# Softmax inverse sums broadcast through device memory instead of through TensorE

**Profile.** One profiled execution on the slowest core, in us unless ns is written; L12 is line 12 of the kernel. 1 busy time (PEld: TensorE's weight loads), 2 busy tenths in 40 slices (PEclk: granted clock), 3 DMA queues, 4 the chain that ended last, 5 costly groups with the idle time before them and its releaser, 6 DMA issues.

```text
span 222.5 us, 4222 instructions
## 1 busy us (share of the span) xinstructions
PE 207.4 (93%) x1312; PEld 152.1 (68%) x1312; DVE 158.7 (71%) x472; ACT 132.6 (60%) x373; POOL 51.7 (23%) x140
## 2 busy tenths in 40 slices
PE   6996999969799999999999999999999999999950
PEld 2664696869676776868677776867777686777730
DVE  5588989765994867659485766858476775857485
ACT  2614303406976677777776777767676776767400
POOL 6370035020410141123014113301411230101111
PEclk9969999997999999999999999999999999999995
DMA  5859200000327760884498087539617862400003
GB/s 147 220 129 370 106 1 0 0 0 4 82 61 172 210 141 13 179 243 87 87 221 213 8 187 222 112 76 236 173 40 158 231 132 53 88 3 1 1 5 93
DMA packets 22861, 25.07 MB, mean 113 GB/s; under 512 B 4910, under 2 KB 15287, under 8 KB 22839
## 3 DMA queue, kind: packets, MB, share of 16 engines
q1 hardware_dynamic: 22838, 24.80, 44.5%
HBM read 13.26 MB, written 0.52 MB: 62 GB/s over the span
## 4 chain that ended last, share of the span: by engine, by line
PE 84%; DVE 6%; issue 3%; ACT 2%; DMA 2%; POOL 1%; POOLq 0%; DVEq 0%
PE bank L832 63%; PE bank L1013 16%; PE bank L1046 4%; DMA x_sb<-x_dram 2%; PE bank L852 1%; POOL rstd L372 1%; ACT hidden L523 1%; PE bank L924 1%; DVE hidden L604 1%; DVE weightT L634 1%; ACT q_both L498 0%; POOLq L59 0%; ACT q_one L500 0%; DVE x_sb L788 0%; DVE stats L771 0%
## 5 line engine op out<-in xcount | busy, mean ns | idle before, releaser
L752 DVE CUSTOM_DVE_ANT_0 neg_s<-bank,bias_sb,neg_null_now 128x512 f32<-128x512 f32 (+3 forms) x128 | 65.8, 544 | 43.2 <-PE bank L832 43.0
L523 ACT ACTIVATE hidden<-neg_s,neg_max 128x512 f32<-128x512 f32 (+3 forms) x128 | 70.8, 555 | 29.3 <-DVE neg_max L752 29.1
L1013 PE MATMUL bank<-ident,hidden 128*128 128x128 f32 x320 | 48.7, 275 | 0.1
L832 PE MATMUL bank<-k_hi,q_both 128*128 128x512 f32 (+3 forms) x128 | 45.6, 362 | 1.1 <-ACT q_one L500 1.1
L832 PE MATMUL bank<-probsT,v_sb 128*64 128x512 f32 (+3 forms) x256 | 44.6, 451 | 0.0
L1013 PEld LDWEIGHTS bank<-ident,hidden 128*128 128x128 f32 x320 | 36.5, 141 | 2.7 <-issue 0.4
L832 PEld LDWEIGHTS bank<-k_hi,q_both 128*128 128x128 f32 x128 | 24.5, 191 | 19.9 <-DVE neg_max L752 17.6
L832 PE MATMUL bank<-k_lo,q_one 65*128 65x512 f32 (+3 forms) x128 | 37.9, 326 | 0.0
L252 ACT ACTIVATE probsT<-bank 128x512 f32<-128x512 f32 x40 | 23.8, 594 | 18.0 <-PE bank L1013 17.9
L254 DVE COPY probsT<-bank 128x512 f32<-128x512 f32 x40 | 27.4, 685 | 1.4 <-PE bank L1013 1.4
L832 PEld LDWEIGHTS bank<-k_lo,q_one 65*128 65x128 f32 x128 | 24.6, 192 | 1.0 <-issue 0.2
(11 more groups left out here) (150 smaller groups left out, 273.7 us busy)
## 6 DMA issues: line engine op xcount, KB each, us to landing
bias_sb<-fside_16xSxS_dram SPq DMA_DIRECT2D x8, 512.0 KB, 5.3
q_both<-q_hi SPq DMA_DIRECT2D x28, 128.0 KB, 2.4
q_both<-q_lo SPq DMA_DIRECT2D x28, 128.0 KB, 2.4
q_one<-q_hi SPq DMA_DIRECT2D x28, 128.0 KB, 2.4
bias_sb<-fside_16xSxS_dram SPq DMA_DIRECT2D x8, 384.0 KB, 4.5
bias_sb<-fside_16xSxS_dram SPq DMA_DIRECT2D x8, 256.0 KB, 3.6
bias_sb<-fside_16xSxS_dram SPq DMA_DIRECT2D x8, 128.0 KB, 2.6
x_sb<-x_dram SPq DMA_DIRECT2D x1, 512.0 KB, 4.1
```

What stands on the lines that cost most here:

```text
L523: nc.scalar.activation(probs[:, b, h, at_t[t]:at_t[t] + w], neg_s[:, (b + i) % 2, off:off + w], ACT.Exp, bias=neg_max[:, b, h * QT + t:h * ...
L752: nc.vector.tensor_tensor_reduce(out=neg_s[:, (b + i) % 2, off:off + w], in0=S_BANK[(b + i) % 2][:, off:off + w], in1=bias_sb[:, par, h, a ...
L832: return nc.tensor.matmul(o, a, b, start=start, stop=stop, skip_group_check=loose)
L1013: last = nc.tensor.transpose(T_BANK[(b + i) % 2][:, cols(c)], probs[:, b, h, at:at + P], ident[:])
```

**Starting point.**

| | before |
|---|---|
| median of 3 runs | 225.86 us (224.26 to 225.95) |
| profiled execution, its own time | 224.18 us |
| its span in the profile | 222.5 us |
| TensorE busy | 207.4 us (93%) |
| VectorE busy | 158.7 us (71%) |
| ScalarE busy | 132.6 us (60%) |
| GpSimd busy | 51.7 us (23%) |
| DMA queue 1 | 24.80 MB, 44.5% of 16 engines' span |

**Reference program.**

```python
x = x + moe(x, cond, ...)
q = (layernorm(x) @ Wq).reshape(b, n, H, DH).transpose(0, 2, 1, 3) * scale
k, v = split(layernorm(x) @ Wkv)              # one key/value head, null key and value in front
sim = einsum('bhid,bjd->bhij', q, k) + bias   # causal and key mask: -max
attn = softmax(sim, axis=-1)
out = einsum('bhij,bjd->bhid', attn, v)
x = x + layernorm(out.reshape(b, n, INNER) @ Wo, g_out)
```

**Modification.** 1/sum of a step (128 queries x 8, padded to 32 columns with zeros) is transposed by VectorE in 32x32 blocks into inv_rows, stored to a scratch tensor in device memory, and read back by two transfers, one per head, each broadcasting 512 values to 64 partitions of inv_wide. The last step keeps the way through TensorE. The bias load of the next pair is issued in the first batch's step of a pair, between these transfers and the query copies; the masking of that bias on GpSimd comes after the first batch's inverses.

```diff
+        inv_dram = nc.dram_tensor("inv_dram", [B, 32, P // 32, 32], f32, kind="Internal").ap()
@@ SyncE
+            def inverse_out(p, b):
+                sp.wait_ge(inv_rows_ok, ordinal(p, b) + 1)
+                if p > 0:
+                    sp.wait_ge(inv_in[b], 32 * p)
+                sp.dma_start(inv_dram[b].rearrange("r a i -> a r i"), inv_rows[:, b, :]).then_inc(inv_out[b], 16)
+            def inverse_in(p, b):
+                sp.wait_ge(inv_out[b], 16 * p + 16)
+                if p > 0:
+                    sp.wait_ge(head_ok, ordinal(p - 1, b) + 1)
+                for h in range(2):
+                    sp.dma_start(inv_wide[h * D:(h + 1) * D, b, :],
+                                 inv_dram[b:b + 1, h * QT:(h + 1) * QT].rearrange("x t a i -> x (t a i)").broadcast_to([D, S])).then_inc(inv_in[b], 16)
             def body(p, par, j):
-                if p + 1 >= PAIRS:
-                    return
                 for b in range(B):
-                    copy_queries(p + 1, b)
-                if p + 2 < PAIRS:
-                    sp.wait_ge(neg_ok, NU * ordinal(p, B - 1) + NU)
-                    load_bias(p + 2, par)
+                    one = back(p, b, 1)
+                    by_dma = one and one != (PAIRS - 1, B - 1)
+                    if by_dma:
+                        inverse_out(*one)
+                        inverse_in(*one)
+                    if b == 0 and p > 0 and p + 1 < PAIRS:
+                        sp.wait_ge(neg_ok, NU * ordinal(p - 1, B - 1) + NU)
+                        load_bias(p + 1, 1 - par)
+                    if p + 1 < PAIRS:
+                        copy_queries(p + 1, b)
@@ GpSimd
-                if any_step(p, b, 2):
-                    pool.wait_ge(wide_ps, n - 1)
                 pool.wait_ge(inv_ok, n + 1)
-                pool.tensor_copy(inv_rep[:, b, :, :]...
+                if (p, b) == (PAIRS - 1, B - 1):
+                    pool.tensor_copy(inv_rep[:]...
...
-                if p + 1 < PAIRS:
-                    causal(1 - par, j + par)
...
                 for b in range(B):
                     inverses(p, b)
+                    if b == 0 and p + 1 < PAIRS:
+                        causal(1 - par, j + par)
@@ ScalarE
-                        if two and i == 0:
-                            act.wait_ge(wide_ps, ordinal(*two) + 1)
+                        if two == (PAIRS - 1, B - 1) and i == 0:
+                            act.wait_ge(wide_ps, 1)
+                            act.wait_ge(head_ok, ordinal(*two) - 1)
                             nc.scalar.activation(inv_wide[:, two[1], :], X_BANK[:], ACT.Copy).then_inc(wide_ok, 1)
@@ VectorE
+            nc.vector.memset(inv_sum[:], 0.0).then_inc(inv_zero, 1)
...
-                nc.vector.reciprocal(inv_sum[:, b, :], full_sum[:, b, :]).then_inc(inv_ok, 1)
+                if p == 0:
+                    dve.wait_ge(inv_zero, 1)
+                nc.vector.reciprocal(inv_sum[:, b, 0:R], full_sum[:, b, :]).then_inc(inv_ok, 1)
+                if (p, b) != (PAIRS - 1, B - 1):
+                    if p > 0:
+                        dve.wait_ge(inv_out[b], 16 * p)
+                    dve.wait_ge(inv_ok, ordinal(p, b) + 1)
+                    nc.vector.transpose(inv_rows[:, b, :], inv_sum[:, b, :]).then_inc(inv_rows_ok, 1)
...
-                dve.wait_ge(wide_ok, ordinal(p, b) + 1)
+                if (p, b) == (PAIRS - 1, B - 1):
+                    dve.wait_ge(wide_ok, 1)
+                else:
+                    dve.wait_ge(inv_in[b], 32 * p + 32)
                 nc.vector.tensor_tensor(headsT[:, half(b)], PV_BANK[:], inv_wide[:, b, :], ALU.mult).then_inc(head_ok, 1)
@@ TensorE
                         if i == 1 and (p + 1 < PAIRS):
                             pe.wait_ge(wq_split, p + 1)
-                            if any_step(p, b, 2):
-                                pe.wait_ge(wide_ok, ordinal(p, b) - 1)
+                            if p > 0:
+                                pe.wait_ge(qlo_ok[1 - b], p + b)
+                            elif b == 1:
+                                pe.wait_ge(qlo_ok[0], 1)
...
                             queries(p + 1, b, 1 - par, X_BANK)
-                        if i == 4 and one and not drain:
-                            inverse_wide(*one)
```

More of the change, by code:

```diff
@@ L161, in moe_then_attention_program @@
         full_sum = sb("full_sum", [P, B, R])
-        inv_sum = sb("inv_sum", [P, B, R])
-        inv_rep = sb("inv_rep", [P, B, QT, 2 * D])
+        inv_sum = sb("inv_sum", [P, B, 32])
+        inv_rows = sb("inv_rows", [P, B, 32])
+        inv_rep = sb("inv_rep", [P, QT, 2 * D])
+        inv_dram = nc.dram_tensor("inv_dram", [B, 32, P // 32, 32], f32, kind="Internal").ap()
         inv_wide = sb("inv_wide", [P, B, S])
@@ L183, in moe_then_attention_program @@
         inv_rep_ok, wo_sum_ok = sems("inv_rep_ok wo_sum_ok")
+        inv_out, inv_in = sems("inv_out inv_in", B)
+        inv_zero, inv_rows_ok = sems("inv_zero inv_rows_ok")
         bias_ok, null_now_ok = sems("bias_ok null_now_ok", 2)
@@ L427, in inverses @@
                 pool.tensor_tensor(full_sum[:, b, :], row_sum[:, b, :], null_exp[:, b, :], ALU.add).then_inc(sum_ok, 1)
-                if any_step(p, b, 2):
-                    pool.wait_ge(wide_ps, n - 1)
                 pool.wait_ge(inv_ok, n + 1)
-                pool.tensor_copy(inv_rep[:, b, :, :].rearrange("p t (h d) -> p h t d", h=2),
-                                 inv_sum[:, b, :].rearrange("p (h t) -> p h t", h=2).unsqueeze(3).broadcast_to([P, 2, QT, D])).then_inc(inv_rep_ok, 1)
+                if (p, b) == (PAIRS - 1, B - 1):
+                    pool.tensor_copy(inv_rep[:].rearrange("p t (h d) -> p h t d", h=2),
+                                     inv_sum[:, b, 0:R].rearrange("p (h t) -> p h t", h=2).unsqueeze(3).broadcast_to([P, 2, QT, D])).then_inc(inv_rep_ok, 1)
             def body(p, par, j):
@@ L1033, in weigh_values, with inverse_wide @@
                 last.then_inc(pv_ps, 1)
[L1035 to L1044, removed]
+            def inverse_wide():
+                pe.wait_ge(inv_rep_ok, 1)
                 for t in range(QT):
-                    last = nc.tensor.transpose(X_BANK[:, cols(t)], inv_rep[:, b, t, :], ident[:])
+                    last = nc.tensor.transpose(X_BANK[:, cols(t)], inv_rep[:, t, :], ident[:])
                 last.then_inc(wide_ps, 1)
@@ L1093, in body @@
                         if drain and (b, i) == (0, 3):
-                            inverse_wide(*one)
+                            inverse_wide()
                         if i >= 3 and one:
```

**Outcome.** New time over old: 1.0324, so slower.

| | before | after |
|---|---|---|
| median | 225.06 us (223.79 to 225.95, 4 runs) | 232.25 us (231.24 to 233.29, 4 runs) |
| profiled execution: own time, span | 224.18, 222.5 us | 231.91, 230.0 us |
| TensorE busy | 207.4 us (93%) | 209.0 us (91%) |
| ScalarE, GpSimd busy | 132.6, 51.7 us | 124.8, 43.0 us |
| DMA queue 1 | 24.80 MB | 28.98 MB |

The change made the kernel slower: ratio 1.0324, 95% interval 1.0246 to 1.0403. The forecast was 219.7 us. Some executions of one kernel end more than 1.5% behind its fastest; in what follows medians are of all executions, ratios and intervals of the others alone, and the median of those others stands beside them.

The account below looks back on a forecast made before the run. TensorE was taken to bound the attention loop: 15 x 0.41 = 6.2 us off it, the added latency fitting within 8.7 us, gave 219.7 us, 8 times in 10 between 217.8 and 224.5.

Parts of the forecast that it names:

- The gain: TensorE, attention loop: inv_rep transposes leave 15 of 16 steps, 0.41 us each, so 6.2 us should go.
- The chain in a free queue: Store and two broadcast reads of 1/sum: an estimated 5 to 6 us when the queue is free.
- The chain under load: Store perhaps queued behind bias load and query copies: chain still ends with 1 to 2 us to spare of 8.7.
- The victim: VectorE gets the reads some 2 us late in each of 7 pairs, holds back the next scores; TensorE waits.
- way to slower: Store queues behind bias and query copies: costs 14 us against 6 saved, about 234 us; slower by over 1%, chance 0.12.
- The clock: TensorE, attention loop: taken as busy all 20.00 us from 100 to 120 at full clock; no slower clock forecast.
- The bias order: Bias load issued a few us later, before query copies, masking after first inverses: bias still there several us before use.
- The chance: Whole kernel: faster by over 1% with chance 0.80, within 1% 0.08, slower by over 1% 0.12.

**Why the prediction of a gain was wrong.**

**The main cause.** The change puts 1/sum through device memory, and the store takes 4.4 to 5.0 us where a bias load and query copies are in front of it on the DMA engines, which is once in a pair of heads (in five of six pairs; 3.1 us in the sixth), against 2.0 to 2.9 us behind query copies alone. SyncE, which issues all transfers in order, must stand until the store has landed before it may issue the reads and the next query copies. Its work for a pair of heads then takes 19.5 us by the timeline (query copies 3.77 and 4.36, store to reads 4.76 and 1.98, reads 2.38, bias load with its gaps 2.22) against 19.0 us of TensorE. What does not fit is late. Two runs show it: with reads that need no store, at the same traffic and issues, the kernel took 219.5 us; with the store still awaited but the bias loads cut to 32 columns, 219.8 us; the change took 232.25, and with neither store nor reads it was 219.0, the floor. From the first to the last multiplication into headsT these four took 135.5, 135.3, 146.5 and 135.3 us. SyncE's standing is one half only: with ScalarE or GpSimd issuing store and reads the kernel still took 227.4 and 229.7 us, since ScalarE then stood for the store in its place, and with GpSimd VectorE waited 18.4 us for the values.

**The gain: right.** The prediction took 0.41 us per step off TensorE, 15 times, 6.2 us. Steps without a late transfer are 0.38 us shorter (9.51 against 9.89), and with neither store nor reads the kernel took 219.0 us, against 224.6 before in the same group of runs, 5.6 us less. The forecast of 219.7 us was a forecast of the change without its latency.

**The chain in a free queue: right.** 5 to 6 us were estimated for store and reads. Measured where no bias load is in front: 2.0 us from store to reads, and a read of 128 KB lands 2.9 us after its issue (the median), the second being issued some 0.6 us later; 5.5 us.

**The chain under load: the step that failed.** The prediction saw that the store of one batch may queue behind bias load and query copies, and gave the chain 1 to 2 us to spare even so. That was a guess, without a sum. The rows before showed the load, a bias load of 1.28 MB, the largest part of it landing in 5.3 us, with six query copies of 128 KB behind it; what it does to a store only the runs showed. The store behind them needs 4.4 to 5 us and the reads 3 to 4, with their issues an estimated 9.5 in all. The time from reciprocal to use was 8.7 us in the step that the prediction read, 9.3 in the step whose store comes behind the bias load, and 8.9 in that step once the transposes are gone, so nothing was left to spare. It came out at 7.6 to 13.0 us in the loop after the change.

**The victim: not the one named.** The way to slower was told as reads that land some 2 us late, VectorE waiting, 14 us lost, 234 us. The size was nearly right (232.25 is 13.3 us above the 219.0 with neither store nor reads), by luck, since the way was another: VectorE waited 3.6 us for the broadcast values, while TensorE waited 5.3 us in four gaps for query copies that SyncE had issued late. The prediction counted transfers and their landing but never SyncE's time: each query copy holds its queue some 0.64 us, twelve of them 7.7 us of a pair, before any wait. With bias load and masking put back in their old place (225.3 us; its profiled execution took 230.3) it was VectorE that waited, 12.9 us, and the query copies were in time.

**The clock: left out.** After the longest gap, 2.1 us, TensorE ran the next 6.8 us at 1.2 GHz (granted 0.50), and that step took 13.6 us instead of 9.5: the wait cost nearly twice its length.

**The bias order: half right.** That the moved bias load costs nothing by itself was right: alone, in the kernel before, it made no difference (ratio 0.998, 0.9926 to 1.0035). Together with the store it made 7 us, 232.25 against 225.3 without it.

**The chance.** A way to slower was known, and its time within 2 us, but being slower got 0.12. A chain whose slack is an estimate of 1 to 2 us out of 8.7, on a queue whose load is only known on average, deserved far more.

What would have worked: with GpSimd (or ScalarE) issuing store and reads, and the softmax sums and their reciprocal taken about 2 us earlier, the kernel took 220.9 us, ratio to before 0.985 (0.973 to 0.997; ScalarE 0.987, 0.975 to 0.999), faster than both by a margin that just clears the noise. With the issuer alone changed it took 229.7 (GpSimd) or 227.4 us (ScalarE), with the early sums alone 224.0. A bias load issued where no store follows it was not tried.

**What to carry to other kernels.**

Before a value is sent through device memory, add up the chain store, wait, read at the load of the very stretch in which it runs, not in a free queue, and compare it with the time between producer and user. Then add up the issuing engine itself, its issues and its waits, over one period: a wait in an in-order issuer holds back every transfer behind it, and these may be the ones that are needed first. If the chain is close, let an engine with nothing behind the wait issue it, and produce the value earlier.

**What the runs showed of the hardware.**

- A 16 KB store in 128-byte pieces let its waiter go on after 1.93 to 3.3 us behind query copies alone, even with the DMA engines full for the first microsecond (1.98 us at 139.71), and after 3.1 to 7.1 us behind a bias load and query copies, whether it was issued by SyncE (3.1 to 5.0 in the change) or by ScalarE (4.1 to 7.1).
- One broadcast read of 256 KB written as [2, 64, 512] took 7.1 to 9.7 us from issue to the use of its data and cost the kernel 59 us against two reads of 128 KB (291.5 against 232.25 us): the shape of an access pattern, not its bytes, set its time.
- TensorE ran at 1.2 GHz (granted 0.50) from 112.2 to 119.0 us after standing 2.13 us. After gaps of 0.69 and 0.74 us the clock stayed at 1.00, but so it did after a gap of 2.48 us in the kernel with the bias load put back: the length of the gap alone did not decide.
